# Two-layer block with routed experts: bf16 router operands padded to 128 rows, context attention done per 128-token tile, one gates load, a late b2 load, and other instruction orders

**Profile.** How to read it: one execution, slowest core, us unless ns; L and a number is a source line. 1 busy time by engine, 2 the same in 40 slices (tenths; PEclk the granted TensorE clock), 3 DMA queues, 4 the chain that set the end, 5 groups by cost and what they waited for, 6 DMA issues and landing times.

```text
span 118.7 us, 2021 instructions
## 1 busy us (share of the span) xinstructions
PE 105.8 (89%) x602; PEld 73.8 (62%) x602; DVE 81.8 (69%) x280; ACT 64.3 (54%) x145; POOL 48.8 (41%) x68
## 2 busy tenths in 40 slices
PE   7897927879999998889999999999999999868892
PEld 6494422353576777748679967777767777434641
DVE  0029299989979999999999879876967286306001
ACT  0544217475454757447585347775369755874430
POOL 2027079852897634966736701720040006302100
DMA  3968992000000000000000000000001000100101
GB/s 82 399 222 236 299 260 64 0 0 0 3 6 0 0 3 0 0 0 6 3 3 0 0 0 6 0 0 0 0 8 44 0 0 0 47 0 0 50 0 44
DMA packets 5435, 5.29 MB, mean 45 GB/s; under 512 B 1056, under 2 KB 4512, under 8 KB 5360
## 3 DMA queue, kind: packets, MB, share of 16 engines
q1 hardware_dynamic: 4560, 4.30, 13.0%
q10 hardware_dynamic: 864, 0.86, 2.1%
HBM read 4.63 MB, written 0.52 MB: 43 GB/s over the span
## 4 chain that ended last, share of the span: by engine, by line
PE 62%; DMA 9%; ACT 7%; POOL 7%; DVE 6%; issue 5%; ACTq 2%; POOLq 0%; DVEq 0%
PE psG L1290 12%; PE psU L1303 11%; PE psY L1340 10%; DMA b_rows<-in_b 9%; PE psL L1394 6%; PE psC L1323 4%; PE psL L1377 2%; POOL prod L252 2%; POOL prod L243 2%; PE psL L1401 2%; PE psA L1277 2%; PE psA L1265 2%; PE psG L1164 1%; PE psA L1271 1%; ACT L1046 1%
## 5 line engine op out<-in xcount | busy, mean ns | idle before, releaser
L1290 PE MATMUL psG<-xnTB,w_gate 128*128 128x256 f32 x64 | 17.2, 392 | 0.7 <-ACT gated L1024 0.7
L1303 PE MATMUL psU<-xnTB,w_up 128*128 128x256 f32 x64 | 16.9, 387 | 0.1
L1340 PE MATMUL psY<-w_down,hid 128*128 128x128 f32 x128 | 16.8, 278 | 0.0
L1340 PEld LDWEIGHTS psY<-w_down,hid 128*128 128x128 f32 x128 | 15.8, 191 | 1.1 <-issue 0.8
L622 DVE TENSOR_TENSOR glu<-gated,psU 128x512 f32<-128x512 f32 x16 | 10.9, 678 | 4.6 <-PE psU L1303 4.0
L1024 ACT ACTIVATE gated<-psG 128x512 f32<-128x512 f32 x16 | 9.6, 598 | 7.5 <-PE psG L1290 7.4
L1290 PEld LDWEIGHTS psG<-xnTB,w_gate 128*128 128x128 f32 x64 | 11.0, 190 | 3.2 <-issue 2.2
L630 DVE TENSOR_TENSOR hid<-glu,psC 128x512 f32<-128x512 f32 x16 | 10.9, 680 | 3.1 <-PE psC L1323 2.1
L295 POOL TENSOR_TENSOR rstdD<-mvD,neg_half 128x2 f32<-128x2 f32 x4 | 2.8, 701 | 24.7 <-DVE mvD L428 24.7
L252 POOL TENSOR_TENSOR prod<-attn,kv 128x1024 f32<-128x1024 f32 x4 | 9.4, 2360 | 8.3 <-DVE attn L479 8.3
L1303 PEld LDWEIGHTS psU<-xnTB,w_up 128*128 128x128 f32 x64 | 11.2, 190 | 2.4 <-issue 1.3
(11 more groups left out here) (160 smaller groups left out, 212.8 us busy)
## 6 DMA issues: line engine op xcount, KB each, us to landing
X<-in_x SPq DMA_DIRECT2D x4, 128.0 KB, 8.0
w_gate<-in_experts_in SPq DMA_DIRECT2D x1, 512.0 KB, 8.8
w_up<-in_experts_in SPq DMA_DIRECT2D x1, 512.0 KB, 10.5
w_down<-in_experts_out SPq DMA_DIRECT2D x1, 512.0 KB, 9.7
ctxM<-in_ctx_m SPq DMA_DIRECT2D x1, 512.0 KB, 6.8
out<-X SPq DMA_DIRECT2D x4, 128.0 KB, 2.0
w_kv<-in_ctx_kv ACTq DMA_DIRECT2D x1, 384.0 KB, 4.9
w_head<-in_head SPq DMA_DIRECT2D x1, 384.0 KB, 5.6
```

The source lines that it names most:

```text
L1290: ins = T.matmul(psG[:, q * W[c]:(q + 1) * W[c]], w_gate[:, pair * P:(pair + 1) * P], xnT["B"][:, 0:W[c]], start=True, stop=True)
L1303: ins = T.matmul(psU[:, q * W[c]:(q + 1) * W[c]], w_up[:, pair * P:(pair + 1) * P], xnT["B"][:, 0:W[c]], start=True, stop=True)
L1340: ins = T.matmul(psY[:, t * D:(t + 1) * D], hid[:, k % 2, q * W[c] + t * P:q * W[c] + (t + 1) * P], w_down[:, PER_STEP[c] * k + q, :], sta ...
```

**Starting point.**

| what | before |
|---|---|
| time, median of 3 (range) | 122.08 us (120.97 to 123.1) |
| profiled execution: time / span | 120.48 us / 118.7 us |
| TensorE busy | 105.8 us (89%) |
| VectorE busy | 81.8 us (69%) |
| ScalarE busy | 64.3 us (54%) |
| GpSimd busy | 48.8 us (41%) |
| chain that ended last, by engine | TensorE 62%, DMA 9%, ScalarE 7%, GpSimd 7%, VectorE 6%, issue 5% |

**Computes.**

```python
x = x + jnp.tanh(g_xattn[0]) * _L0_xattn_ref(_layernorm(x), ctx_1024, Wq, Wk, Wv, Wo)       # stage A
x = x + jnp.tanh(g_ffn[0])   * _L0_ffn_ref(_layernorm(x), router_weight, router_bias, w_gate, w_up, w_down)  # B
x = x + jnp.tanh(g_xattn[1]) * _L1_xattn_ref(_layernorm(x), ctx_1024, W, b)                  # C
x = x + jnp.tanh(g_ffn[1])   * _L1_ffn_ref(_layernorm(x), U1, V1, b1, U2, V2, b2)            # D
# x: (16, 64, 128), ctx_1024: (16, 64, 128), all float32
# A: per token, 16 heads of width 8; softmax over the 8x8 products of the head dimension
# B: 16 experts of width 64; scores = sigmoid(logits), best 2 of 4 groups, best 4 experts,
#    weights normalised and times 2.5; out = sum_e combine[:, e] * (silu(x@wg_e.T) * (x@wu_e.T)) @ wd_e.T
# C: ex = x@W.T + b; eo = ctx@W.T + b; softmax(ex @ eo.T over the 64 tokens of the same sequence) @ ctx
# D: P = x@U1; H = gelu(P@V1 + b1); (H@U2)@V2 + b2
```

**Modification.** The selection matrix, the transposed pieces and the piece buffer grow from 48 to 128 rows or columns (zeros beyond 48), still bf16. Stage C works on whole tiles: one 128x128 score product per tile, with a bias tile that holds -1e30 where the two sequences cross, a softmax over 128 columns, and one context product per tile with 128 rows. The gates come in one load, b2 is loaded last by the sync queue under its own semaphore, and the lists of all engines are reordered. Of the lists only the start and the end of some are shown.

```diff
 PARTS = 3
+PART_SLOTS = P // EXPERTS
 FF, RANK = 512, 32
...
-        select_s = sb("select_s", [PARTS * EXPERTS, EXPERT_PAIRS, P], BF16)
+        select_s = sb("select_s", [P, EXPERT_PAIRS, P], BF16)
-        ctxM = sb("ctxM", [SEQ, TOKENS // SEQ, D])
+        ctxM = sb("ctxM", [P, ALL_TILES, D])
-        r_parts = sb("r_parts", [P, TILES, PARTS, EXPERTS], BF16)
-        combT = sb("combT", [PARTS * EXPERTS, CT], BF16)
+        r_parts = sb("r_parts", [P, TILES, PART_SLOTS, EXPERTS], BF16)
+        combT = sb("combT", [P, CT], BF16)
-        beo = sb("beo", [P, ALL_TILES, SEQ])
-        align = sb("align", [P, TILES, SEQ])
+        beo = sb("beo", [P, ALL_TILES, P])
+        align = sb("align", [P, TILES, P])
-        probs = sb("probs", [P, TILES, SEQ])
+        probs = sb("probs", [P, TILES, P])
-        probsT = sb("probsT", [SEQ, CT])
+        probsT = sb("probsT", [P, CT])
...
-        combP = psA[0:PARTS * EXPERTS, CT + TILES * EXPERTS:CT + TILES * EXPERTS + CT // 2].bitcast(BF16)
+        combP = psA[:, CT + TILES * EXPERTS:CT + TILES * EXPERTS + CT // 2].bitcast(BF16)
...
             sp.dma_start(ctxM[:], ctx_m).then_inc(s_ctxM, 16)
+            sp.dma_start(b2_rows[:], b2.partition_broadcast(P)).then_inc(s_b2, 16)
...
             nc.gpsimd.memset(neg_half[:], -0.5).then_inc(s_half, 1)
+            nc.gpsimd.memset(beo[:], MASKED).then_inc(s_masked, 1)
+            nc.gpsimd.memset(r_parts[:, :, PARTS:, :], 0.0).then_inc(s_padded, 1)
...
+            rstd("B", 0)
             down_scale(0)
-            rstd("B", 0)
-            rstd("A", 1)
             down_scale(1)
-            rstd("A", 2)
             score_pieces(0)
             attn_value_product(1)
...
-                    ins = V.scalar_tensor_tensor(align[:, t, :], psL0[:, CT + t * SEQ:CT + (t + 1) * SEQ],
+                    ins = V.scalar_tensor_tensor(align[:, t, :], psL0[:, CT + t * P:CT + (t + 1) * P],
...
             a_value0(0)
-            a_score_product(1)
             a_value1(0)
             norm_stats("A", 1)
-            a_scores0(1)
+            a_score_product(1)
+            norm_aggregate("A", 1)
             a_out(0)
             norm_stats("B", 0)
             norm_aggregate("B", 0)
-            norm_aggregate("A", 1)
+            a_scores0(1)
+            norm_stats("A", 2)
             a_scores1(1)
+            norm_stats("A", 3)
...
             act.dma_start(w_early[:], early).then_inc(s_early, 16)
-            act.dma_start(gates_s[:, 0:2], gates[0:1, :].partition_broadcast(P)).then_inc(s_gates, 16)
-            act.dma_start(gates_s[:, 2:4], gates[1:2, :].partition_broadcast(P)).then_inc(s_gates, 16)
-            act.dma_start(b2_rows[:], b2.partition_broadcast(P)).then_inc(s_gates, 16)
+            act.dma_start(gates_s[:], gates.partition_broadcast(P)).then_inc(s_gates, 16)
...
             def gate_tanh(c):
-                act.wait_ge(s_gates, 48)
+                act.wait_ge(s_gates, 16)
                 S.activation(tg[:], gates_s[:], ACT.Tanh).then_inc(s_tanh, 1)
...
             def beo_copy(c):
                 act.wait_ge(s_beoP, 1)
-                S.copy(beo[:].rearrange("p n m -> p (n m)"), psC[:]).then_inc(s_beo, 1)
+                act.wait_ge(s_masked, 1)
+                for s in range(2):
+                    own = slice(s * SEQ, (s + 1) * SEQ)
+                    S.copy(beo[own, :, own], psC[own, :].rearrange("p (n m) -> p n m", m=SEQ)).then_inc(s_beo, 1)
...
-                S.activation(probsT[:, 0:W[c]], psL0[0:SEQ, 0:W[c]], ACT.Copy, scale=tg[0:SEQ, 1:2]).then_inc(s_probsT, 1)
+                S.activation(probsT[:, 0:W[c]], psL0[:, 0:W[c]], ACT.Copy, scale=tg[:, 1:2]).then_inc(s_probsT, 1)
...
             wq_copy(0)
+            kv_copy(0)
             a_q1(0)
-            kv_copy(0)
-            router_copy(0)
             kv_copy(1)
             kv_copy(2)
+            gate_tanh(0)
             kv_copy(3)
-            gate_tanh(0)
+            v2_scale(0)
+            wo_scale(0)
             a_exp(0)
+            wx_copy(0)
+            eo_copy(0)
             gate_copy(0)
+            u1_copy(0)
+            eo_copy(1)
             a_q1(1)
-            eo_copy(0)
-            wx_copy(0)
-            wo_scale(0)
+            router_copy(0)
             up_copy(0)
             a_valT(0)
+            xs_scale("B", 0)
             gate_copy(1)
-            eo_copy(1)
-            xs_scale("B", 0)
             xn_copy("B", 0)
...
             c_exp(2)
             xn_copy("D", 1)
+            c_probsT(2)
             d_gelu(0, 1)
-            c_probsT(2)
             d_gelu(1, 1)
-            load_exp(1)
-            d_qT(1)
             xn_copy("C", 3)
             xs_scale("D", 2)
+            d_qT(1)
+            c_exp(3)
             xn_copy("D", 2)
-            c_exp(3)
             d_gelu(0, 2)
             c_probsT(3)
             load_gelu(2)
@@ -1307,6 +1313,7 @@
             def b_comb(c):
                 if c == 0:
                     pe.wait_ge(s_select, 32)
+                    pe.wait_ge(s_padded, 1)
...
             def c_scores(c):
                 pe.wait_ge(s_xnT["C"], c + 1)
                 for t in range(SIZES[c]):
-                    for s in range(2):
-                        at = t * P + s * SEQ
-                        tok = FIRST[c] * P + at
-                        ins = T.matmul(psL0[s * SEQ:(s + 1) * SEQ, CT + t * SEQ:CT + (t + 1) * SEQ], xnT["C"][:, at:at + SEQ],
-                                       keysT[:, tok:tok + SEQ], start=True, stop=True)
+                    tok = (FIRST[c] + t) * P
+                    ins = T.matmul(psL0[:, CT + t * P:CT + (t + 1) * P], xnT["C"][:, t * P:(t + 1) * P],
+                                   keysT[:, tok:tok + P], start=True, stop=True)
                 ins.then_inc(s_alignP, 1)
 
             def c_pT(c):
                 for t in range(SIZES[c]):
...
                 for t in range(SIZES[c]):
                     pe.wait_ge(s_probs, FIRST[c] + t + 1)
-                    ins = T.transpose(psL0[0:SEQ, t * P:(t + 1) * P], probs[:, t, :], ident)
+                    ins = T.transpose(psL0[:, t * P:(t + 1) * P], probs[:, t, :], ident)
                 ins.then_inc(s_probsP, 1)
...
                 pe.wait_ge(s_probsT, c + 1)
                 for t in range(SIZES[c]):
-                    for s in range(2):
-                        at = t * P + s * SEQ
-                        ins = T.matmul(psL0[s * SEQ:(s + 1) * SEQ, CT + t * D:CT + (t + 1) * D], probsT[:, at:at + SEQ],
-                                       ctxM[:, 2 * (FIRST[c] + t) + s, :], start=True, stop=True)
+                    ins = T.matmul(psL0[:, CT + t * D:CT + (t + 1) * D], probsT[:, t * P:(t + 1) * P],
+                                   ctxM[:, FIRST[c] + t, :], start=True, stop=True)
                 ins.then_inc(s_avP, 1)
...
             warm_start(2)
             warm_start(3)
+            warm_start(4)
             wq_center(0)
+            warm_start(5)
+            a_kv(0)
             a_q(0)
-            a_kv(0)
             a_kv(1)
-            router_center(0)
-            warm_start(4)
             a_kv(2)
             a_kv(3)
+            router_center(0)
             eo_product(0)
+            wx_center(0)
             eo_product(1)
-            warm_start(5)
...
+            warm_tail(0)
+            c_xT(3)
             d_q(0, 1)
             d_q(1, 1)
-            warm_tail(0)
-            c_xT(3)
+            c_scores(3)
+            warm_tail(1)
             d_v2(1)
-            c_scores(3)
+            warm_tail(2)
+            warm_tail(3)
             d_xnT(2)
-            warm_tail(1)
+            d_ff(0, 2)
+            warm_tail(4)
+            warm_tail(5)
             c_pT(3)
-            d_ff(0, 2)
             d_ff(1, 2)
             c_av(3)
             d_q(0, 2)
             d_q(1, 2)
-            warm_tail(2)
+            warm_tail(6)
             d_v2(2)
-            warm_tail(3)
             d_xnT(3)
             d_ff(0, 3)
             d_ff(1, 3)
-            warm_tail(4)
             d_q(0, 3)
-            warm_tail(5)
             d_q(1, 3)
-            warm_tail(6)
+            warm_tail(7)
             d_v2(3)
-            warm_tail(7)
...
-    select = np.zeros((PARTS * EXPERTS, EXPERT_PAIRS, P), bf16)
+    select = np.zeros((P, EXPERT_PAIRS, P), bf16)
...
-        "ctx_m": c(cx.reshape(TOKENS // SEQ, SEQ, D).transpose(1, 0, 2)),
-        "gates": np.stack([c(g_xattn), c(g_ffn)]), "early": c(early), "late": c(late),
+        "ctx_m": c(cx.reshape(ALL_TILES, P, D).transpose(1, 0, 2)),
+        "gates": np.concatenate([c(g_xattn).reshape(1, 2), c(g_ffn).reshape(1, 2)], axis=1), "early": c(early), "late": c(late),
```

More of the change, by code:

```diff
@@ L379, in _ @@
             rstd("B", 1)
+            rstd("A", 2)
             attn_fold(2)
@@ L733, in _ @@
             norm_aggregate("B", 1)
+            b_glu(2, 0)
             a_scores0(2)
-            b_hidden(2, 0)
+            b_hidden(1, 0)
             b_glu(3, 0)
             a_scores1(2)
```

(161 more changed lines are left out.)

174 lines of the change are left out of this document (74 added, 100 removed).

**Predicted.** It took the first chunk's stage A, then nearly full TensorE with VectorE close behind, then a serial tail as bounds; 1.5 + 0.6 + 0.8 - 0.3 - 0.4 + 0.4 = 2.6 us off 122.1 gave 119.5, with orders 119.2, range 116.8 to 121.6.

**Outcome.** Change in run time: -5.6%.

| what | after |
|---|---|
| time, median of 4 (range) | 114.62 us (114.57 to 114.98) |
| before beside it, median of 4 | 121.73 us |
| ratio, 95% interval | 0.944 (0.938 to 0.950) |
| profiled execution: time / span | 114.59 us / 112.7 us |
| TensorE / VectorE / ScalarE / GpSimd busy | 100.8 / 81.0 / 66.4 / 49.9 us |

The change takes 7.1 us off the median, where 2.9 us were forecast. In the two profiled executions it is 5.9 us (120.48 to 114.59).

What follows compares the result with a forecast made beforehand.

Steps and rivals of the forecast that it cites:

- the padding: The 32 48-row bf16 matmuls at 274 ns: full rows stream the same columns, a better-hidden weight load gives some 0.8 us.
- The orders: Unknown benefits of the fitted orders may add a little, taking the forecast from 119.5 to 119.2 us.
- The start: First chunk: with b2 moved away, exponentials start when scores are ready, 1.3 us; full stretch 1.8 us earlier, 1.5 reaching the end.
- the further 0.5 us: Start: key and value copy goes ahead of the query copy, so VectorE's first product starts perhaps 0.5 us earlier (estimate).
- The context attention: Full stretch: 16 context products instead of 32 save 0.6 us; wider alignments and maxima cost VectorE about 1 us, 0.3 showing.
- The tail: After about 98 us: the last chunk's wider softmax costs 0.4 us, fewer zero matmuls between the last products give 0.4 us.
- The slower way: Tail with fewer zero matmuls drops to half clock, its 4.43 us doubling; half the gains lost too: 125 us; over 2% slower 0.05.

**Why the prediction was wrong.**

It forecast 119.2 us, with 116.8 to 121.6; measured were 114.62 us. The direction was right and the size was not. The time that the padding saves was mis-sized most; the reordered lists and the time that the sum started from follow.

**The main cause of the outcome, and the step that failed most: the padding.** The prediction took 0.8 us for it, for "a weight load that hides better". Alone on the kernel before, the padding gave 3.2 us (120.27 to 117.08 us), more than any other part by itself, and undoing it in the kernel after cost 2.3 us (116.89 against 114.62 us). All the other parts together, without it, gave 3.4 us (120.27 to 116.89 us), where the prediction had 2.1 us for them. So the padding is the largest single cause, and lists, loads and tiles together weigh about as much. The variants and the kernel after ran in different sessions, between which the kernel before moved by up to 1.1 us (121.38, 120.27 and 120.70 us), so such differences are good to about that.

In the trace of before, a pair of 48-row spread matmuls holds TensorE for 0.32 us from start to next start, the full-array step ahead of it takes 0.96 us and the down step behind it 1.00 us; among full-array work the three take 0.22, 0.86 and 0.90 us. That is 0.3 us for a spread, and as much for a pair of 48-column transposes of the pieces (0.22 against 0.11 us, and 0.1 us on either side). With 16 spreads and four transposes it makes at most 6 us of TensorE time, an estimate from those rows; where such groups stand side by side or next to short steps it is less. Between the two profiles that differ in the padding alone, TensorE's busy time fell from 104.3 to 100.8 us. The prediction priced the 48-row matmuls by their own mean of 274 ns, which is the same with 128 rows (273 ns), and did not look at the steps on either side. Its reason pointed the right way: the weights of a 128-row group start 0.11 us before its matmul, while behind a gate or up product no weights are loaded for 0.33 us ahead of a 48-row or 64-row group. With 64 rows instead of 128 the kernel after takes 117.19 us, as with 48 (116.89 us), and the pair 0.32 us again, so half of the array is no better.

The Trainium skill, TensorEngine Tiling (Array Packing), Key Properties, says that changing the tiling mode drains TensorE. The traces agree: 0.1 us is lost ahead of such a group, and 0.2 us from its start to the end of the step behind it. The 64-column float32 transposes of before lost none (0.89 and 0.90 us for the down steps around them); why they differ was not tried.

**What was left over of it.** Undoing the padding in the kernel after costs 2.3 us, not 3.2. With the new lists VectorE is busy 19.73 of 20 us between 30 and 50 us, and the third chunk of stage B starts at 54.63 us with the padding and at 54.90 without it. There the padding frees time on an engine that no longer sets the pace; only behind it does it pay, and the last down product ends 2.6 us earlier.

**The orders were left out of the sum but for 0.3 us.** Given the other parts, going back to the old lists costs 2.2 us (116.87 against 114.62 us). Part of this is work that is packed better: with the old operands and old loads, at a granted clock of 1.00 in both, the new lists take 31.27 us from the first to the third chunk of stage B where the kernel before takes 33.15, with VectorE busy 19.35 instead of 18.68 us of 20. Part may be clock: with the old lists and all other parts of the change, TensorE's clock was 0.71 between 25 and 30 us. How the 2.2 us divide between the two was not tried.

**The start: 1.3 us right, the further 0.5 us did not show.** The exponentials of the first chunk started 1.26 us earlier (12.90 against 14.16 us), as forecast. The further 0.5 us was for a first product that would start earlier, as the key and value copy went ahead of the query copy. It started at 8.20 instead of 8.08 us, and the query copy was now the last to come. Counted from the copy of the query weights it did come 0.3 us sooner (2.37 against 2.67 us), but that copy itself started at 5.83 instead of 5.41 us. Over the ten traces it started anywhere from 4.82 to 5.83 us, so one pair of traces can't settle half a microsecond here. The first normalised chunk of stage B came 1.3 us earlier, not 1.8.

**The loads are worth what the list makes of them.** In the old lists the new loads alone gave 1.4 us (120.70 to 119.27 us, the ratio's interval reaching to 1.002), and from the first product to the first exponentials the time fell by 1.4 us (6.08 to 4.70). In the new lists, which run the tanh ahead of the fourth key and value copy, putting the old three loads back costs 4.3 us (118.88 against 114.62 us): the tanh waits 3.83 us for b2, TensorE 4.28 us for the copy, and its clock is then 0.62 between 15 and 20 us. The new lists with the old operands and old loads are even slower than before (122.57 against 120.27 us). The parts do not add up, and orders and loads are one change.

**The context attention: forecast right on the engines, no gain at the end.** The context products came down from 0.58 to 0.44 us for a chunk, 0.6 us in all as forecast; the alignments rose from 277 to 345 ns and the maxima from 284 to 417 ns, 1.1 us on VectorE as forecast. Alone on the kernel before, it took 121.02 against 120.27 us, a ratio of 1.007 (1.000 to 1.015), so the 0.3 us that the prediction had left over as its gain are not borne out.

**The tail.** The prediction put 0.4 us of cost for a wider softmax against 0.4 us of gain for fewer zero matmuls. From the first stage-C alignment of the last chunk to the end it took 17.40 us against 17.48 before, so the sum of the two is borne out. The single terms are not: whole tiles alone lengthened this stretch by 0.2 us (to 17.69), and with the new lists and the old operands it took 17.53. Ahead of that alignment 0.7 us was lost, as it now comes 3.2 instead of 2.4 us behind the last down product. The slower way, a clock lost for want of zero matmuls, did not happen: the clock was 0.96 between 104 and 112.7 us.

**The clock at the start of the sum.** The sum was subtracted from 122.1 us, the median of three executions whose clocks are not on record. The profiled execution of before had a clock of 1.00 and took 120.48 us, and in later sessions executions of before at a clock of 1.00 took 119.4 to 120.4 us and those at 0.971 to 0.986 took 120.8 to 123.3 us. After had 0.996 to 0.998 in its four and spread over 0.4 us. The prediction had no term for a clock that the kernel after keeps; the difference of the medians (7.1 us) against that of the profiled executions (5.9 us) puts it at about 1.2 us, an estimate.

**What to carry to other kernels.**

A small bf16 matmul of 48 or 64 rows between full-array products cost time here in the step ahead of it, in itself and in the step behind it. Padding its operands to 128 with zeros streams no more columns and took that cost away. Look for it in the distance from one start to the next and in the weight loads, not in the mean of the group, and measure it: the 64-column float32 transposes of this kernel did not have it. When lists and loads are changed together, an early wait is worth what stands behind it in that list. Check first which engine becomes the full one, since a saving on the other is then lost.

**What the runs showed of the hardware.**

- A partial-array pair of bf16 spreads took 0.32 us against 0.22 us. The full-array float32 step ahead of it took 0.96 against 0.86 us and the down step behind it 1.00 against 0.90 us, alike for 48 and 64 rows. A step with such groups on both sides took 1.06 us. The weight load itself was not the price: 94 ns for 48 rows and 100 ns for 128.
- A pair of float32 transposes with 64 columns took 0.22 us, as with 128, and the steps around it 0.89 and 0.90 us.
- TensorE's clock fell around idle time: busy 0.73 of 5 us between 10 and 15 us, it was granted 0.69 there and 0.62 between 15 and 20 us, and two products took 2.04 us instead of 1.10, which is near the lower of its two levels (1.2 and 2.4 GHz). With 3.99 of 5 us busy between 20 and 25 us another variant was granted 0.71 in the next 5 us; the kernel before, with 3.50 of 5 us busy there, kept 1.00.
- The same kernel was granted a mean clock of 1.00 in some executions and 0.986 or 0.971 in others, and took 119.4 to 120.4, 120.8 to 122.0 and 121.2 to 123.3 us.
